# Attention stage of a two-layer adaLN kernel: the router's steps moved among the slots

### What is the reference?

```python
h = _layernorm(x) * (1 + ca) + sa
x = x + ga * attention(h, Wq, bq, Wk, bk, Wv, bv, Wo, bo)   # softmax over 512 keys
h = _layernorm(x) * (1 + cb) + sb
logits = jnp.einsum('bsd,ed->bse', h, Wr) + br
top_v, top_i = jax.lax.top_k(logits, 2)
top_w = jax.nn.softmax(top_v, axis=-1)
...                       # two layers of the chosen experts, weighted with top_w
x = x + gb * _layer_norm(h + tgt2, gamma, beta)
```

### Which lines change?

The transposes of a group's hidden rows and its ranks move to the head of TensorE's slot, behind the turned probabilities. Logits and rows back are done in the slot of the transposes, where they stood one slot later; places on VectorE and the scatters on GpSimd come one slot sooner. ScalarE takes the hidden rows ahead of its exponential, and the rows back in that slot. The logits' bank is given back by a semaphore of its own, `q_lg`, and the banks are numbered in the new order.

```diff
@@ order of the bank uses
+            if m - 4 in ends_at:
+                used(("rank", ends_at[m - 4]), "u_dve")
+            if m - 2 in ends_at:
+                used(("h4", ends_at[m - 2]), "u_act")
             if c == 0 and seq(b + 1):
                 used(("v", b + 1), "u_dve")
...
             if m - 2 in ends_at:
-                used(("h4", ends_at[m - 2]), "u_act")
-            if m - 3 in ends_at:
-                used(("lg", ends_at[m - 3]), "u_dve")
-                used(("row", ends_at[m - 3]), "u_act")
-            if m - 4 in ends_at:
-                used(("rank", ends_at[m - 4]), "u_dve")
+                used(("lg", ends_at[m - 2]), "q_lg")
+                used(("row", ends_at[m - 2]), "u_act")
@@ GpSimd
                 for j in range(NC):
-                    if m - 5 - j in ends_at and j < groups[ends_at[m - 5 - j]][2]:
-                        scatter(ends_at[m - 5 - j], j)
+                    if m - 4 - j in ends_at and j < groups[ends_at[m - 4 - j]][2]:
+                        scatter(ends_at[m - 4 - j], j)
@@ ScalarE
+                if m - 2 in ends_at:
+                    q = ends_at[m - 2]
+                    s, _, n = groups[q]
+                    filled(act, ("h4", q))
+                    if q >= 2:
+                        filled(act, ("row", q - 2))
+                    ac.activation(h4[:, q % 2, 0:n * P], bank_of(("h4", q))[:, 0:n * P], ACT.Identity, scale=mod[:, 1, 4, s:s + 1], bias=mod[:, 1, 3, s:s + 1]).then_inc(S["u_act"], 1)
                 n = m + 3
                 if chunk(n):
                     wait(act, "sc_max", n + 1)
...
@@ ScalarE: rows back leave at m - 2 (before: m - 3), the exponential of the router stays at m - 3
@@ VectorE
-                if m - 5 in ends_at:
-                    q = ends_at[m - 5]
+                if m - 4 in ends_at:
+                    q = ends_at[m - 4]
                     s, c0, n = groups[q]
                     filled(dve, ("rank", q))
...
-                    v.tensor_tensor(lg4[:, 0:n], ..., ALU.add).then_inc(S["u_dve"], 1)
+                    v.tensor_tensor(lg4[:, 0:n], ..., ALU.add).then_inc(S["q_lg"], 1)
@@ TensorE
                 if chunk(m + 1):
                     turn_p(m + 1)
+                if m - 4 in ends_at:
+                    ranks(ends_at[m - 4])
+                if m - 2 in ends_at:
+                    hidden_rows(ends_at[m - 2])
                 if chunk(m + 3):
                     scores(m + 3)
                 if chunk(m):
                     attend(m)
...
                 if m - 2 in ends_at:
-                    hidden_rows(ends_at[m - 2])
-                if m - 3 in ends_at:
-                    logits(ends_at[m - 3])
-                    rows_back(ends_at[m - 3])
-                if m - 4 in ends_at:
-                    ranks(ends_at[m - 4])
+                    logits(ends_at[m - 2])
+                    rows_back(ends_at[m - 2])
```

More of the change, by code:

```diff
@@ L922, in layer1 @@
             "sc_mm", "sc_max", "sc_exp", "p_t", "p_act", "p_dve", "p_rinv", "pv_mm", "x_new",
-            "b_stats", "b_mv", "b_ve", "b_rs", "b_xn", "q_max", "q_at", "q_diff", "q_exp", "q_mask", "q_ms", "q_base",
+            "b_stats", "b_mv", "b_ve", "b_rs", "b_xn", "q_max", "q_at", "q_diff", "q_exp", "q_mask", "q_ms", "q_base", "q_lg",
             "q_rank", "q_mr", "q_pos", "q_wa", "q_w0", "q_w1", "f_cnt",
@@ L971, in slots @@
                 body(m, m // NC, m % NC)
-        use, acts, dves = {}, [0], [0]
+        use, acts, dves, lgs = {}, [0], [0], [0]
         def used(key, reader):
-            count = acts if reader == "u_act" else dves
+            count = acts if reader == "u_act" else dves if reader == "u_dve" else lgs
             count[0] += 1
@@ L1159, in body @@
                     q = ends_at[m - 2]
[L1160 to L1164, removed]
-                if m - 3 in ends_at:
-                    q = ends_at[m - 3]
                     s, c0, n = groups[q]
-                    wait(act, "q_diff", q + 1)
-                    wait(act, "q_w1", q)
-                    ac.activation(eexp[:, 0:n], ediff[:, 0:n], ACT.Exp).then_inc(S["q_exp"], 1)
                     filled(act, ("row", q))
@@ L1174, in body @@
                     ac.activation(row[:, s * NC + c0:s * NC + c0 + n, 1, 0:D], src, ACT.Copy).then_inc(S["u_act"], 1)
+                if m - 3 in ends_at:
+                    q = ends_at[m - 3]
+                    n = groups[q][2]
+                    wait(act, "q_diff", q + 1)
+                    wait(act, "q_w1", q)
+                    ac.activation(eexp[:, 0:n], ediff[:, 0:n], ACT.Exp).then_inc(S["q_exp"], 1)
             slots(body)
@@ L1325, in body @@
                     filled(dve, ("lg", q))
-                    v.tensor_tensor(lg4[:, 0:n], bank_of(("lg", q))[:, 0:n * NE].rearrange("p (c e) -> p c e", c=n), over_chunks(k.br[:], n), ALU.add).then_inc(S["u_dve"], 1)
+                    v.tensor_tensor(lg4[:, 0:n], bank_of(("lg", q))[:, 0:n * NE].rearrange("p (c e) -> p c e", c=n), over_chunks(k.br[:], n), ALU.add).then_inc(S["q_lg"], 1)
                     read(dve, ("lg", q))
```

### What does the profiler show before the change?

The page is one execution under the profiler, slowest core; times in us unless marked ns, Lnnn a source line. Parts: engine busy times, 40 slices in busy tenths (PEclk is TensorE's granted clock), DMA queues, the critical chain, the costliest instruction groups (busy, mean ns, idle before and its releaser), DMA issues.

```text
span 688.3 us, 13883 instructions
## 1 busy us (share of the span) xinstructions
PE 568.8 (83%) x3533; PEld 468.1 (68%) x3533; DVE 445.4 (65%) x1662; ACT 348.1 (51%) x959; POOL 277.1 (40%) x326
## 2 busy tenths in 40 slices
PE   6698989898989899872898888885379999999593
PEld 3477778787878787761476556565269999999541
DVE  3546767676767575774388667885836666666357
ACT  4746656556656564331555535442135665656324
POOL 3203241324241413231112444756736666666423
PEclk9889999999999999795799998997579999999988
DMA  9499999910000000001700001111122222222283
GB/s 285 156 213 179 182 176 171 192 26 1 0 1 2 1 1 0 1 0 51 237 1 8 25 25 32 37 37 39 49 52 71 73 69 68 72 64 73 74 221 107
DMA packets 74847, 52.92 MB, mean 77 GB/s; under 512 B 10392, under 2 KB 68760, under 8 KB 74512
## 3 DMA queue, kind: packets, MB, share of 16 engines
q1 hardware_dynamic: 69200, 41.30, 30.3%
q0 software_dynamic: 4320, 8.99, 3.9%
q10 hardware_dynamic: 1248, 1.71, 0.7%
HBM read 40.88 MB, written 29.48 MB: 102 GB/s over the span
## 4 chain that ended last, share of the span: by engine, by line
PE 24%; issue 11%; POOL 7%; DVE 6%; ACT 2%; DMA 1%; SPq 0%; another core or an unknown queue 0%; ACTq 0%; POOLq 0%; DVEq 0%
PE bank L1576 10%; PE bank L1594 9%; POOL queue L1070 6%; PE bank L1567 1%; ACT h_all L1138 1%; DVE nmx L1254 1%; DVE st_f L1412 1%; POOL rs_b L1079 1%; DMA h_all<-results 1%; DVE ng L1431 1%; PE bank L1461 1%; PE bank L1603 1%; POOL rs_a L1085 0%; PE bank L1604 0%; ACT nn L1212 0%
## 5 line engine op out<-in xcount | busy, mean ns | idle before, releaser
L1095 POOL DMA_INDIRECT results<-yw,xg x71 | 75.5, 1064 | 54.8 <-ACT yw L1187 50.4
L275 POOL TENSOR_TENSOR rr<-ss,half_neg 128x1 f32<-128x1 f32 x32 | 17.5, 548 | 191.5 <-ACT ysq L403 191.5
L1576 PE MATMUL bank<-xt,wc 128*128 128x128 f32 x568 | 77.8, 281 | 2.2 <-issue 2.0
L1594 PE MATMUL bank<-w,ht 128*128 x568 | 75.2, 275 | 0.1
L1576 PEld LDWEIGHTS bank<-xt,wc 128*128 128x128 f32 x568 | 70.5, 195 | 4.8 <-issue 4.1
L1070 POOL DMA_INDIRECT queue<-row,pos x64 | 63.4, 990 | 19.8 <-issue 16.9
L630 PE MATMUL bank<-h_hi,wc_hi 128*128 128x512 f32 x128 | 59.7, 466 | 13.3 <-ACT xc L397 12.2
L1594 PEld LDWEIGHTS bank<-w,ht 128*128 128x128 f32 x568 | 69.1, 192 | 0.2 <-issue 0.2
L1385 DVE COPY wc<-w 128x516 f32 x71 | 34.9, 492 | 38.9 <-PE bank L1576 32.3
L1495 PEld LDWEIGHTS bank<-vv,work 128*128 128x128 f32 x256 | 35.1, 207 | 36.1 <-issue 35.1
L631 PE MATMUL bank<-h_hi,wc_lo 128*128 128x512 f32 x128 | 52.6, 411 | 0.0
(11 more groups left out here) (273 smaller groups left out, 1481.2 us busy)
## 6 DMA issues: line engine op xcount, KB each, us to landing
queue<-in_pad_rows SPq DMA_DIRECT2D x8, 2178.0 KB, 33.2
xg<-queue SPq DMA_DIRECT2D x71, 66.0 KB
w<-in_w SPq DMA_DIRECT2D x2, 2048.0 KB, 10.6
rows<-mod_rows SPq DMA_DIRECT2D x8, 384.0 KB, 6.1
h_all<-results SPq DMA_DIRECT2D x8, 256.0 KB, 4.7
work<-results SPq DMA_DIRECT2D x8, 256.0 KB, 5.1
out_x<-x SPq DMA_DIRECT2D x8, 256.0 KB, 2.3
results<-yw,xg POOLq DMA_INDIRECT x71
```

What stands on the lines that cost most here:

```text
L1095: pool.indirect_dma_start(k.results, bass.IndirectOffsetOnAxis(ap=xg[:, c, D:D + 1].bitcast(I32), axis=0), yw[:, c, :], None).then_inc(S[f ...
L1576: mm = t_.matmul(bank[(2 if g < NG // 2 else 6) + p][:, g * P:g * P + P], wc[:, p, g * P:g * P + P], xt[:, p, :], start=True, stop=True)
L1594: mm = t_.matmul(bank[4 + p][:, 0:D], ht[:, p, g * P:g * P + P], w2[:, e, g, :], start=(g == 0), stop=(g == NG - 1))
```

### What were the times without the change?

| | |
|---|---|
| time, median of 3 runs | 687.89 us (687.67 to 690.38) |
| the profiled execution | 690.12 us, span 688.3 us, granted TensorE clock 0.924 |
| TensorE matmul busy (PE) | 568.8 us, 83% of the span |
| VectorE busy (DVE) | 445.4 us, 65% |
| ScalarE busy (ACT) | 348.1 us, 51% |
| GpSimd busy (POOL) | 277.1 us, 40% |
| scatters into the queue, POOL L1070 | 64, 63.4 us, first at 374.9 us, last at 499.4 us |
| one sequence of the attention, 412.35 to 432.82 us | PE 17.36, DVE 14.30, ACT 9.40, POOL 9.96 us of 20.47; PE clock 0.83 |

### Faster or slower?

The edit cost 4.2% of the run time.

The changed kernel takes 717.82 us (median of 10 runs, 711.83 to 724.44), the kernel before 688.88 us (10 runs, 684.59 to 691.37): a ratio of 1.0415, 95% interval 1.0368 to 1.0463, so 29 us slower. The run at 724.44 us fell into a slower state of the chip, and the ratio leaves it out.

What follows compares the result with a forecast made beforehand. It took the attention stage, where TensorE and VectorE hand work over in every slot, as what sets the time. 687.9 + 20 (2.8 us for each of seven sequences) - 2.5 at the end gave about 705 us, range 688 to 722.

Steps and rivals of the forecast that it cites:

- The lost head start of scores and product with V: Attention stage: waits for normalised rows and masks come ahead of scores and product with V; 2.8 us for each of seven sequences.
- the 1.7 us at the first update behind the transposes: After normalised rows at 417.02, transposes, scores and product come first; next update of x not before 420.3 instead of 418.56.
- 1.0 us in the slot of the ranks: Two small products, scores and product with V lie ahead of an update of x that was at 429.00; about 1.0 us more.
- The lower clock: TensorE stands still over 4 us in one piece; product with V 1.91 instead of 1.13 us; some sequences lose 1 to 2 us.
- The tail: At the end, two of the twelve GpSimd scatters behind the last rs_b move ahead of it, giving back about 2.5 us.
- The other side: Waits at slot heads fall where VectorE is later anyway; only scatters ending 5 us earlier remains: 683 us; faster by over 0.5%: 0.15.

### Why was the prediction right on the direction and short of the cause?

**The main cause.** TensorE works through its products in the order of its program (in the sequence shown the scores start at 431.90 us, behind transposes that waited until 431.02), and VectorE can't go on without the next scores. The change put router work that has to wait for another engine ahead of those scores, in two ways. Transposes and ranks went to the head of a slot, where they wait for VectorE: 47.2 us of waiting in all (21.4 + 25.8). And logits and rows back went into the slot of the transposes, ahead of the next slot's scores. VectorE's wait for scores rose from 1.4 to 31.1 us, and the last update of x came 32.5 us later. Each way is enough by itself. With transposes and ranks at the head alone the kernel took 715.06 us beside 691.86 before. With the ranks alone put sooner, but behind scores and product, it took 694.79 us beside 691.02 before; with logits and rows back moved sooner on top of that, 723.54 us. In neither of the two slow kernels does ScalarE take the hidden rows ahead of its exponential, so that part of the change isn't needed for the cost; alone it was not tried.

**The two parts don't add.** Each costs about 23 to 29 us alone, and the whole change costs 29. The traces show one reason: with the transposes at the head and ScalarE taking the hidden rows ahead of its exponential, the logits wait 0.7 us in all for ScalarE; with the transposes at the end of the slot they waited 24.1 us. So the first part pays much of the second part's wait, and brings one of its own. How the rest is shared was not tried.

**The lost head start of scores and product with V was forecast, and is there.** The trace shows TensorE idle for 4.82 us in one piece at the head of the slot, the scores behind it, and VectorE waiting 2.14 us.

**What the forecast left out.** It charged nothing to the move of logits and rows back; it held the wait at the heads to be the whole cost. That step failed. With scores and product put ahead of transposes and ranks again, and all else of the change kept, the kernel still took 714.42 us, ratio 1.0336, and the wait for scores, 5.15 us, stood one slot further on. That the range of 688 to 722 us held is in part luck: two costs of 23 and 29 us that added up would have gone far beyond it.

**The head start was forecast at 2.8 us for each of seven sequences, some 20 us, and that was too small.** Measured: the lag of x behind the kernel before grew from 0.2 to 32.5 us in the whole change, 4.6 us for each of seven (32.3 / 7). With transposes and ranks at the head alone it grew from 0.3 to 24.9 us, 3.5 us for each (24.6 / 7): this is the part that the term was made for. The largest step of the whole change is 10 us in the sixth sequence, the first one that is routed in halves. Of the two terms inside the 2.8 us, the 1.7 us at the first update behind the transposes is borne out where the lower clock is kept away: with extra products that fill TensorE's wait, the lag rose there by 1.6 us in three of five sequences, in the whole change by 3.7 to 4.0 in four of five. The other, 1.0 us in the slot of the ranks, isn't seen as a steady step: there the lag rose by about 1.1 us in two of these sequences and fell in three.

**The lower clock was forecast as 1 to 2 us for some sequences, but had next to no room in the sum:** of the 2.8 us for a sequence, 1.7 and 1.0 are the two terms just told, and 0.1 is left. In the changed kernel 19 of 54 records of scores and products took 1.3 us or longer, 5 of 54 before. With extra products that fill the wait, 5 of 54 did, and the kernel took 711.96 us, ratio 1.0298 in place of 1.0415: about 8 us. So the mechanism was named, and the sum undersized it. The Trainium skill, page "TensorE: Matmul & The Clock Gate", section "What's actually happening", says that an idle TensorE is throttled to 1.2 GHz and a busy one gets 2.4 GHz. The trace agrees: the same four transposes took 1.09 us behind a wait of 4.82 us and 0.63 us where the wait was filled. Not every long wait shows it, though: once in the changed kernel they took 0.63 us behind a wait of 4.51 us.

**The tail was forecast to give back 2.5 us, by two scatters that move ahead of the last rs_b** (the reciprocal standard deviations that GpSimd makes for the router's rows). They did move: ten scatters stand behind it, before twelve, 1.26 us apart with 0.30 us of it idle. But the tail gave back 1.1 us alone: 15.4 us from the last update of x to the last scatter, before 16.5. GpSimd waits 1.61 us for places among these ten. With the ranks alone sooner the kernel was no faster, 694.79 us beside 691.02 before. The scatters stand ahead of rs_b on GpSimd and wait for their places, and VectorE then waits for rs_b: 10.7 us in that run, 8.5 us in the whole change, 3.0 us before.

**The other side**, that the waits would fall into time in which VectorE is the later engine, didn't come about. At these points VectorE is the engine that waits: 31.1 us for scores, 9.9 us for products with V.

### What carries over to other kernels?

When one engine feeds another a slot ahead, look up which of its instructions the other needs next, and put no wait for a third result ahead of it in program order. To put a step earlier costs more than the step's own time where it waits for another engine there: logits and rows back, behind a ScalarE copy and ahead of the next scores, cost 28.8 us here (694.79 to 723.54). Undoing one of two such moves may show little, as the wait turns up one slot on: try each part alone in the kernel before.

The Trainium skill, page "Perfetto Trace Analysis", section "Optimization Strategy", says that the same gap repeated over a stretch can mean too few buffers. Here waits of 4.5 to 4.8 us before the transposes repeat in four sequences, and putting the transposes elsewhere in TensorE's order, with the same banks, halved the waits (11.2 us in all in place of 21.4): this gap came from the order. The time didn't fall with it (716.66 us): VectorE still waited 18.2 us for scores.

### What was not expected of the hardware?

- GpSimd's scatters follow one another at 1.26 us (0.96 us and an idle 0.30), and a small operation behind them waits its turn. Asking for scatters one slot sooner thus made a 0.72 us operation (rs_b) later, and VectorE's wait for it rose from 3.0 to 10.7 us.
- The profiled run of the kernel before has stops of VectorE that its trace puts down to nothing of the program ("remote"): the longest are 5.9 us from 465.6 us and 3.3 us up to 404.0 us. The changed kernel's list of VectorE's waits in this stage has none of that kind. What they were stays open; they make the single steps of the lag less sure than the medians.
